# Two other PSUM banks for the second pair of up-projection blocks

**Profile.** How to read it: one execution, slowest core, us unless ns; L and a number is a source line. 1 busy time by engine, 2 the same in 40 slices (tenths; PEclk the granted TensorE clock), 3 DMA queues, 4 the chain that set the end, 5 groups by cost and what they waited for, 6 DMA issues and landing times. The chain is left out here.

```text
span 1672.4 us, 33177 instructions
## 1 busy us (share of the span) xinstructions
PE 1493.6 (89%) x10617; PEld 1204.0 (72%) x10617; DVE 1393.4 (83%) x2892; ACT 1168.8 (70%) x3256; POOL 730.8 (44%) x742
## 2 busy tenths in 40 slices
PE   4489999999999999999999889679999999999976
PEld 3366677677676666676766667468888999999975
DVE  5788788889789889888888844558999999999896
ACT  2247787888788878788788777574766666666552
POOL 1121132333333333333234132333777767777785
PEclk7699999999999999999999977689999999999998
DMA  4000011111011011111110010436766766677662
GB/s 128 28 29 29 11 56 39 37 54 41 32 54 44 29 54 50 34 53 41 41 45 30 17 36 27 139 116 189 173 173 147 174 151 159 166 173 173 151 165 52
DMA packets 116556, 139.70 MB, mean 84 GB/s; under 512 B 20881, under 2 KB 95362, under 8 KB 116482
## 3 DMA queue, kind: packets, MB, share of 16 engines
q1 hardware_dynamic: 87120, 107.30, 20.9%
q0 software_dynamic: 26592, 29.92, 9.3%
q10 hardware_dynamic: 2770, 1.56, 0.3%
HBM read 91.36 MB, written 42.44 MB: 80 GB/s over the span
## 5 line engine op out<-in xcount | busy, mean ns | idle before, releaser
L1523 POOL DMA_INDIRECT out<-ey,etoken x142 | 256.5, 1807 | 141.2 <-DMA out<-ey,etoken 65.9
L1247 ACT ACTIVATE probs<-ps,nmax 128x128 f32<-128x128 f32 x768 | 270.8, 402 | 29.1 <-DVE nmax L1807 29.1
L989 PE MATMUL ps<-w_hl,h_hi 128*128 128x384 f32 x852 | 251.9, 366 | 6.0 <-DVE ey L1995 5.6
L1293 ACT ACTIVATE h_full<-ps,eb 128x512 f32<-128x512 f32 (+1 forms) x234 | 157.8, 674 | 124.3 <-PE ps L974 124.2
L991 PE MATMUL ps<-w_hl,h_lo 128*128 128x192 f32 x852 | 215.1, 252 | 0.0
L1956 DVE TENSOR_TENSOR h_lo<-h_full,h_hi 128x512 fp32r<-128x512 f32 (+1 forms) x234 | 191.7, 881 | 5.5 <-ACT h_hi L1294 5.3
L1807 DVE TENSOR_REDUCE nmax<-ps 128x6 f32<-128x768 f32 x128 | 120.3, 951 | 86.8 <-PE ps L893 86.7
L1247 ACT ACTIVATION_READ_ACCUMULATOR probs<-ps,nmax 128x1 f32 x768 | 186.8, 243 | 0.0
L1513 POOL TENSOR_TENSOR w_lo<-w_raw,w_hi 128x1536 fp32r<-128x1536 f32 x38 | 153.1, 4029 | 36.1 <-ACT w_hi L1273 36.1
L989 PEld LDWEIGHTS ps<-w_hl,h_hi 128*128 128x128 f32 x852 | 162.6, 191 | 6.7 <-issue 6.7
L991 PEld LDWEIGHTS ps<-w_hl,h_lo 128*128 128x128 f32 x852 | 165.2, 194 | 0.0
(11 more groups left out here) (334 smaller groups left out, 3574.4 us busy)
## 6 DMA issues: line engine op xcount, KB each, us to landing
w_raw<-in_L_ffn_w SPq DMA_DIRECT2D x38, 576.0 KB, 4.5
ex<-expert_rows_in SPq DMA_DIRECT2D x32, 528.0 KB, 5.4
w_raw<-in_L_ffn_w SPq DMA_DIRECT2D x38, 384.0 KB, 5.3
w_raw<-in_L_ffn_w SPq DMA_DIRECT2D x76, 192.0 KB, 5.7
xt<-in_x SPq DMA_DIRECT2D x16, 768.0 KB, 4.5
hA_kept<-hA SPq DMA_DIRECT2D x16, 384.0 KB, 2.6
out<-resC SPq DMA_DIRECT2D x16, 384.0 KB, 2.6
expert_rows_in<-xt SPq DMA_DIRECT2D x9, 528.0 KB, 4.3
```

The source lines that it names most:

```text
L989: nc.tensor.matmul(ps[:, 4 + s, 0:2 * C], h_hi[b][:, m, q], w2_hl[b][:, m, :], start=(m == 0), stop=False)
L1247: last = nc.scalar.activation(probs[:, t % 2, HJ * c + j, :], ps[:, 4 + j, c * P:(c + 1) * P], ACT.Exp, bias=nmax[:, t, j, c:c + 1], accum ...
L1293: nc.scalar.activation(h_full[:, m, 0:n], ps[:, m % 4, 0:n], ACT.Gelu, bias=eb1[u][:, m:m + 1])
L1523: nc.gpsimd.indirect_dma_start(total, bass.IndirectOffsetOnAxis(ap=etoken[u][:, s:s + 1], axis=0), ey[b][:, s, :], None, bounds_check=NB * ...
```

**Timings so far.**

- median of 3 runs: 1673.08 us (1671.29 to 1673.83)
- the profiled execution: 1674.21 us, span 1672.4 us
- PE busy: 1493.6 us (89%)
- DVE busy: 1393.4 us (83%)
- ACT busy: 1168.8 us (70%)
- POOL busy: 730.8 us (44%)

**Computes.**

```python
def _L0_ffn_ref(x, in_weight, in_bias, out_weight):
    B, S, D_IN, D_HID, D_OUT = (32, 128, 192, 768, 192)
    xt = x.reshape(-1, in_weight.shape[1])
    h = jax.nn.gelu(jnp.einsum('td,hd->th', xt, in_weight) + in_bias, approximate=False)
    out = jnp.einsum('th,ho->to', h, out_weight)
...
h = h + _L0_ffn_ref(_layernorm(h, axis=-1), L0_ffn_in_weight, L0_ffn_in_bias, L0_ffn_out_weight)
h = h + _L1_attn_ref(_layernorm(h, axis=-1), ...)
```

**Patch.** Outside the fill, blocks 2 and 3 are computed in banks 4 and 5 instead of 2 and 3, and ScalarE reads them there. They wait until the products of query, key and value of the third tile (`t == 2`) have been copied out of these banks, and no longer for the GELUs of blocks 0 and 1. Blocks 4 and 5 stay in banks 2 and 3 and wait for the GELUs of blocks 0 and 1, which were the last to use them. The order of the instructions on each engine is the same.

```diff
--- before.py
+++ after.py
@@ -355,6 +355,14 @@
                 return dict(r=0, k=0, v=0)
             return dict(r=4, k=0, v=6) if g < 2 else dict(r=6, k=0, v=0)
 
+        def in_fill(gb):
+            return isinstance(gb, int) and gb < 2
+
+        def up_bank(gb, m):
+
+
+            return 2 + m % 2 if in_fill(gb) or m // 2 != 1 else 4 + m % 2
+
         def queries_bank(t):
 
 
@@ -796,17 +804,22 @@
                 if isinstance(g, int) and g == 0 and m == 0:
                     pe.wait_ge(S["up_split"], 1)
                 pe.wait_ge(S["b_low"], g + 1)
-                if m >= 2:
-                    pe.wait_ge(S["hid_ready"], FM * g + m - 1)
+                if in_fill(g):
+                    if m >= 2:
+                        pe.wait_ge(S["hid_ready"], FM * g + m - 1)
+                elif m in (2, 3):
+                    pe.wait_ge(S["qkv_out"], G * (g - 1) + 3)
+                elif m >= 4:
+                    pe.wait_ge(S["hid_ready"], FM * g + m - 3)
                 terms = ((up_hi, hTB), (up_hi, hTB_lo), (up_lo, hTB))
                 for n, (w, x) in enumerate(terms):
-                    nc.tensor.matmul(ps[:, 2 + m % 2, :], w[:, m % 2, m * P:(m + 1) * P], x[:, m % 2, :],
+                    nc.tensor.matmul(ps[:, up_bank(g, m), :], w[:, m % 2, m * P:(m + 1) * P], x[:, m % 2, :],
                                      start=(n == 0), stop=False)
                 if m % 2:
                     for n, (w, x) in enumerate(terms):
                         for k in range(2):
                             q = m - 1 + k
-                            last = nc.tensor.matmul(ps[:, 2 + k, :], w[rest(k), 1 - k, q * P:(q + 1) * P],
+                            last = nc.tensor.matmul(ps[:, up_bank(g, q), :], w[rest(k), 1 - k, q * P:(q + 1) * P],
                                                     x[rest(k), 1 - k, :], start=False, stop=(n == 2))
                     last.then_inc(S["up_psum"], 2)
 
@@ -1225,7 +1238,7 @@
                 if isinstance(g, int) and g == 0 and m == 0:
                     act.wait_ge(S["b1_stored"], 16)
                 act.wait_ge(S["up_psum"], FM * g + m + 1)
-                nc.scalar.activation(hid[:, m, :], ps[:, 2 + m % 2, :], ACT.Gelu,
+                nc.scalar.activation(hid[:, m, :], ps[:, up_bank(g, m), :], ACT.Gelu,
                                      bias=b_up[:, m:m + 1]).then_inc(S["hid_ready"], 1)
 
             def c_qkv(g, t):
```

**Forecast.** It took TensorE as nearly full in steady rounds, sharing the lead with VectorE at the up-projection. About 2.7 us over 14 groups plus up to 1 us, partly swallowed, gave 1673.1 - 2.5 = 1670.6 us, range 1666.5 to 1673.5.

**Outcome.** Faster: a run takes 0.54% less time than it did.

The changed kernel takes 1665.05 us against 1673.56 us before, medians of six executions each; the ratio is 0.9946 with an interval of 0.9922 to 0.9971. It is faster by 8.5 us where 2.5 us were forecast, and lies 1.5 us under the stated range. Its six executions lie between 1656.75 and 1678.2 us, those of the kernel before between 1671.29 and 1679.09 us; over the 23 executions beside the last experiments the kernel before spread almost as far, 1668.03 to 1684.21 us. The execution that was profiled is the slowest of its six, 1678.2 us, so its span isn't read here as the gain; a second trace of the same kernel comes with the experiments.

The account below looks back on a forecast made before the run.

Parts of the forecast that it names:

- What the full rounds gain: Steady rounds: VectorE's wait for the tanh, 0.19 us a round, goes; over 14 groups about 2.7 us.
- The size given to the last two groups: Last two groups, where VectorE is less loaded: estimated up to 1 us more gain.
- the part that later waits should swallow: Later in the round: waits take back part of the forward shift; no separate size given.
- the clock was counted as a risk only: Pause at the keys: a longer one may make the clock fall more often, about 1.5 us lost each; slower: 0.09.
- the sum of the prediction: Whole kernel: 1673.1 - 2.5 = 1670.6 us, from the steady rounds and last two groups less swallowed shift.
- The feared slowdown: Wait for kT: clock falls in every round instead of every third, nine more, 1673 + 14 = 1687 us; slower: 0.09.

**Why the prediction was wrong.**

A round is here the stretch from VectorE's copy of one group's transposed keys out of PSUM (the key copy) to the same copy of the next group.

**What the full rounds gain was right, in mechanism and size.** The forecast had TensorE's saved 1.36 us a round come back as a wait for VectorE's key copies, and VectorE move forward only by its wait for ScalarE's tanh, 0.19 us a round. Measured: a full round went from 60.93 to 60.72 us, 0.21 us shorter. TensorE's waits for the GELUs, 15.0 us over eleven rounds, vanished and 16.1 us of other waits appeared or grew. Where they came back was only in part as forecast: the wait for the key copies grew from 0.4 to 1.0 us a round and not to 1.5 us, and 0.6 us a round stands earlier, ahead of the transposes of the keys, which ScalarE hasn't finished. With the old banks and waits, but the tanh moved into idle time of ScalarE, the round was 60.73 us as well, so TensorE's pauses there were free. With the banks moved and the old waits kept, the round was 60.99 us and the kernel stood where it had been (ratio 1.0005, 0.9985 to 1.0026). That the banks give nothing by themselves agrees with the Trainium skill, "PSUM — Partial Sum Buffer", section "PSUM bank collisions raise a hardware error": it says that the hardware does not arbitrate or stall when two engines meet in a bank, so there is no stall that other banks could remove.

**The size given to the last two groups was wrong, and that is the main cause of the measured gain.** The prediction put "up to 1 us more" on them because VectorE is less loaded there; it took this from no row, and gave no figure to the part that later waits should swallow. With the change in the last two groups alone the kernel took 1670.19 us, ratio 0.9960 (0.9943 to 0.9977), 6.7 us faster than before; with the change in all groups but these it took 1674.98 us, ratio 0.9995 (0.9975 to 1.0016), no gain that can be measured. In the traces, the three rounds from the key copy of the thirteenth group to that of the last took 172.37, 170.90, 171.69 and 171.74 us in the four kernels whose last two groups wait in the old way, and 165.71, 168.39, 165.22 and 169.86 us in the four executions with the new waits: means of 171.7 and 167.3 us, 4.4 us apart. Behind these rounds nothing was gained: from the last key copy to the end the two sets of four differ by 0.1 us in the mean (single executions took 605 to 614 us there).

**The wait itself was worth 2.0 us and not up to 1.** The first two of these rounds end with the up-projections of the last two groups, and there VectorE does wait for TensorE: 0.78 and 2.17 us ahead of its key copies in the kernel before, none and 2.00 us in the changed one. So what TensorE saves arrives. At full clock throughout, the first round took 57.35 us with the old waits and the early tanh, 57.31 us with the old waits and the banks alone moved, and 56.47 us with the change: 0.9 us. In the second, the stretch from the first product of the up-projection to the key copy went from 9.89 to 8.80 us at full clock: 1.1 us.

**The step that failed within it: the clock was counted as a risk only.** The last of these rounds has no up-projection in it. It took 55.90, 55.97, 55.25 and 55.90 us with the old waits, at granted clocks of TensorE of 0.74, 0.74, 0.77 and 0.74, and 53.96, 53.95, 53.98 and 53.96 us with the new ones, at 0.78 or 0.79: 1.8 us that the sum of the prediction didn't hold. The last 0.6 us of the 4.4 lie in the first two rounds, where the clock fell in some executions and not in others. The pauses of TensorE ahead of the attention scores are the same in the last round (1.14 and 0.58 us), but the score products behind them took 1.57 us before, at a granted clock of 0.54, and 0.94 us with the change, at 1.00; the clock has two levels here, 1.2 and 2.4 GHz. With the change it fell there too, a little later and for a shorter time. The Trainium skill, "TensorE: Matmul & The Clock Gate", section "HAM oscillation — how this bites in real kernels", describes a kernel whose waits for DMA between groups of matmuls make TensorE fall back to its lower clock again and again. The traces here agree only in that TensorE falls back again and again, at clocks of 0.74 to 0.79 in that round; its longest pause in it before the first fall was 1.14 us, and the wait was for VectorE and not for DMA. Which pause decides isn't settled: the change takes two pauses of 0.87 and 0.66 us out of each up-projection, puts one of 0.57 us behind it and also moves all later work, and no run here did the one without the other.

**The feared slowdown did not come in the changed kernel.** The prediction's other side was 1687 us, if the longer pause at the keys made the clock fall in every round. In the traces of the changed kernel most full rounds ran at full clock. Where the clock did fall it could last longer: one round took 66.91 us at a granted clock of 0.90, against 62.46 us at 0.97 in the disturbed rounds of the kernel before. Falls as long stand in rounds with the old waits too: with the last two groups alone changed, one full round, which waits in the old way, took 67.09 us at 0.90. With the change in all groups but the last two, the median granted clock of twelve executions was 0.942, against 0.946 in the kernel before beside them, so some of what was feared may stand in those; the one traced is the fastest of them, with every full round at full clock, and can't show it.

**The sum.** The eleven rounds from the key copy of the second group to that of the thirteenth ran at full clock in two traces: 670.72 us with the banks alone moved and the old waits, 667.59 us with the new waits in all groups but the last two. That is 3.1 us, of which some 0.5 us are the slightly longer rounds of the first, 60.99 us where the kernel before has 60.93. With 4.4 us at the end it is about 7 us. The two timings of the changed kernel gave 8.5 us between the medians (by the interval of the ratio 4.9 to 13.1) and 10.7 us by the ratio (7.0 to 14.6). The single parts measured 6.7 us and, for the full rounds, 0.8 and 2.5 us with intervals that reach zero. About 7 us lies within the first interval and at the lower end of the second; no cause is given for the 1.5 to 4 us that are left.

**What to carry to other kernels.**

Judge a removed wait stage by stage: where another engine sets the pace, the wait only moves (here 15.0 us removed, 16.1 us back), and where the pipeline drains and that engine is less loaded, the same wait is real (2.0 us in the last two groups). Where the granted clock of a stretch is below 1, look at the work ahead of it too: here a change to two up-projections shortened a later round that contains neither by 1.8 us. When a change gives two things at once, run it in one stage alone and in all others: that pair settled here what three other experiments had left open.

**What the runs showed of the hardware that was not expected.**

Falls of the clock in the full rounds come in a few sizes: rounds at a granted clock of 0.97 are about 1.5 us longer than those at full clock, those at 0.95 about 3.0 us and those at 0.90 about 6.2 us. In the traced execution of the kernel before they come in a rhythm, every third round from the round at 399.76 us on: key copies of these stand at 399.76, 584.08 and 768.40 us, 184.3 us apart, and each takes about 62.5 us at 0.97 instead of 60.9. No other trace has this rhythm, and the length of the round doesn't explain it: with the banks alone moved, at 60.99 us a round, no round from the second group to the thirteenth has a fall, and with the last two groups alone changed, at 60.92 us, single rounds of 62.55, 67.09 and 62.50 us have one. One trace of the changed kernel has rounds of 66.91, 62.31 and 63.74 us, another two of 63.58 and 63.73 us. With one or two traces of a kernel it stays open whether the rhythm belongs to the kernel or to that execution. On the whole the time goes with the clock: the changed kernel's fifteen executions lie between 1656.75 us, at a mean granted clock of 0.956, and 1678.2 us, at 0.942. So a single execution can hide a gain of half a per cent, and here it did: the first one traced was slower than the kernel before.
